# Keys to token rows by the DMA crossbar in two 16-bit planes, in a fused attention and feed-forward layer

**Trace summary.** The page is one execution under the profiler, slowest core; times in us unless marked ns, Lnnn a source line. Parts: engine busy times, 40 slices in busy tenths (PEclk is TensorE's granted clock), DMA queues, the critical chain, the costliest instruction groups (busy, mean ns, idle before and its releaser), DMA issues.

```text
span 1126.3 us, 21615 instructions
## 1 busy us (share of the span) xinstructions
PE 1107.8 (98%) x7975; PEld 662.9 (59%) x7975; DVE 767.1 (68%) x1374; ACT 421.7 (37%) x793; POOL 206.4 (18%) x461
## 2 busy tenths in 40 slices
PE   8899999999999999999999999999999999999998
PEld 4456556565565655656565565655656556565554
DVE  7767678576775767767676775767857677576752
ACT  6641714416143261523516134171441614326131
POOL 2411202122030210302103021120212203021011
PEclk9999999999999999999999999999999999999999
DMA  5101101011010200101011010110101101020010
GB/s 171 34 20 34 42 14 42 19 42 33 14 42 19 54 21 23 48 8 51 19 24 51 5 51 19 33 42 14 42 19 42 33 14 42 19 54 2 9 29 19
DMA packets 62302, 36.84 MB, mean 33 GB/s; under 512 B 38864, under 2 KB 58192, under 8 KB 62288
## 3 DMA queue, kind: packets, MB, share of 16 engines
q1 hardware_dynamic: 62288, 36.66, 11.9%
HBM read 19.86 MB, written 8.39 MB: 25 GB/s over the span
## 4 chain that ended last, share of the span: by engine, by line
issue 67%; PE 16%; POOL 10%; DVE 5%; ACT 1%; POOLq 1%; DVEq 0%; ACTq 0%
PE ffn_ps L483 5%; PE att_ps L326 4%; POOL zc L1074 3%; POOL rs L1088 3%; PE ffn_ps L467 2%; PE s_ps L335 2%; POOL z_low L1079 2%; POOL rs L1085 1%; DVE zc L852 1%; DVE kf L846 1%; DVE qf L846 1%; DVE y L923 1%; POOL s_sb L1120 0%; PE att_ps L440 0%; PE att_ps L502 0%
## 5 line engine op out<-in xcount | busy, mean ns | idle before, releaser
L467 PE MATMUL ffn_ps<-h,w 128*128 128x512 f16 x2048 | 472.5, 379 | 0.0
L467 PEld LDWEIGHTS ffn_ps<-h,w 128*128 128x128 f16 x2048 | 193.1, 98 | 233.1 <-issue 22.0
L914 DVE SCALAR_TENSOR_TENSOR h<-ffn_ps,h 128x512 f16<-128x512 f32 x192 | 128.5, 683 | 147.5 <-ACT h L703 144.6
L703 ACT ACTIVATE h<-ffn_ps 128x512 f16<-128x512 f32 x192 | 110.3, 592 | 243.7 <-PE ffn_ps L467 243.0
L859 DVE TENSOR_TENSOR s_sb<-s_ps,causal 128x1024 f32<-128x1024 f32 x120 | 143.8, 1219 | 26.2 <-PE s_ps L376 26.2
L685 ACT ACTIVATE x1p<-x 128x256 f16<-128x256 f32 x64 | 26.7, 417 | 312.4 <-DVE x L899 312.4
L1085 POOL TENSOR_TENSOR rs<-mv,consts 128x1 f32<-128x1 f32 x64 | 12.5, 195 | 611.7 <-DVE mv L885 611.7
L483 PE MATMUL ffn_ps<-w,h 128*128 128x256 f16 x1024 | 117.1, 273 | 3.5 <-DVE y L923 3.5
L866 DVE RECIPROCAL den<-den 128x256 f32<-128x256 f32 x64 | 111.7, 1745 | 7.2 <-ACT den L675 7.2
L483 PEld LDWEIGHTS ffn_ps<-w,h 128*128 128x128 f16 x1024 | 98.9, 98 | 21.1 <-DVE y L923 7.7
L872 DVE TENSOR_TENSOR attn<-att_ps,den 128x256 f32<-128x256 f32 x64 | 27.2, 425 | 77.9 <-PE att_ps L429 77.9
(11 more groups left out here) (88 smaller groups left out, 1292.6 us busy)
## 6 DMA issues: line engine op xcount, KB each, us to landing
xt_sb<-x_t_dram SPq DMA_DIRECT2D x32, 256.0 KB, 2.8
x_sb<-x_dram SPq DMA_DIRECT2D x64, 128.0 KB, 2.0
out_dram<-y SPq DMA_DIRECT2D x64, 128.0 KB, 1.7
h<-k_dram SPq DMA_DIRECT2D x1, 1024.0 KB, 9.5
x1t<-x1p SPq DMA_TRANSPOSE x64, 2.6
h<-k_dram SPq DMA_DIRECT2D x1, 512.0 KB, 6.2
wk<-wk_t_dram SPq DMA_DIRECT2D x2, 128.0 KB, 2.5
wq<-wq_t_dram SPq DMA_DIRECT2D x1, 256.0 KB, 4.3
```

Source lines behind the costliest of these rows:

```text
L467: mm = pe.matmul(ps[:], w1[:, d, m * P:(m + 1) * P], h1[:, h, d, :], start=(d == 0 and h == 0), stop=(d == FT - 1 and h == 1))
L703: act.activation(to[:, 0, m, :], of, ACT.Relu).then_inc(high_ready.sem, 1)
L914: dve.scalar_tensor_tensor(out=to[:, 1, m, :], in0=of, scalar=0.0, in1=to[:, 0, m, :], op0=ALU.max, op1=ALU.subtract).then_inc(low_ready.s ...
```

**Old kernel.**

| what | value |
|---|---|
| median of three runs | 1128.1 us (1127.52 to 1130.13) |
| the profiled execution: its time, its span | 1128.13 us, 1126.3 us |
| TensorE matmul busy | 1107.8 us, 98% of the span |
| VectorE busy | 767.1 us, 68% |
| ScalarE busy | 421.7 us, 37% |
| GpSimd busy | 206.4 us, 18% |
| granted TensorE clock, mean | 0.998 |
| hardware DMA queue, share of 16 engines | 11.9% |

**Reference program.**

```python
qf, kf = softplus(x @ Wq.T) + 1e-6, softplus(x @ Wk.T) + 1e-6    # by head
kv_t = kv_(t-1) + outer(kf_t, v_t);  z_t = z_(t-1) + kf_t
attn_t = (qf_t . kv_t) / (qf_t . z_t + 1e-6)
x = layernorm(x + attn @ Wo.T)
h = relu(s0 * concat([x, -x]) @ w(k0)) * 2      # 1024 wide, w(k) = +1 or -1
h = relu(s1 * h @ w(k1)) * 2                    # 1024 wide
x = layernorm(x + s2 * h @ w(k2))
```

**Change tried.** In the loop, ScalarE splits the first 384 tokens of `kf` into its two 16-bit halves (`halve_k`), SyncE's queue transposes each group's planes through the crossbar (`turn_k` of SyncE), and ScalarE joins them in `k_tok` (`join_k`). The transposes on TensorE and the copies from PSUM stay in the opening only. In ScalarE's program the splits stand ahead of the fourth exponential, `high_z(b, 1)` moves ahead of the joins and the second `pad_v`, and `keep_x1` moves behind the two `denominator` copies.

```diff
+        KT = (C - 1) * P
+        k_half = sb("k_half", [P, G, 2, KT], U16)
+        kt_half = sb("kt_half", [P, G, 2, C - 1, P], U16)
...
+            def turn_k(b):        # SyncE
+
+                for g in range(G):
+                    sp.wait_ge(k_halved.sem, k_halved.at(b, g + 1))
+                    sp.dma_start_transpose(kt_half[:, g, :, :, :].rearrange("p h c d -> p (h c) d"),
+                                           k_half[:, g, :, :].rearrange("p h t -> p (h t)")).then_inc(kt_in.sem, 16)
...
             for f in range(B - 2):
+                turn_k(f + 1)
                 reload(f + 2)
                 finish_rows(f + 1, f)
+            turn_k(B - 1)
             finish_rows(B - 1, B - 2, last=True)
...
-            def transpose_k(b, n, chunks):        # TensorE
-                pe.wait_ge(feat.sem, feat.at(b, G + n + 1))
-                turn_k(s_ps[:, n, :], chunks)
...
             def scores(b, f, c):
...
-                    pe.wait_ge(kt_ready.sem, kt_ready.at(b, C - 1))
+                    pe.wait_ge(feat.sem, feat.at(b, 2 * G))
...
             def state(b, c):
...
+                pe.wait_ge(kt_ready.sem, kt_ready.at(b, G))
+                sum_kv(c, kv_v)
...
                 if att:
                     project_v(b, 1)
-                    transpose_k(b, 0, (0, 1))
-                    transpose_k(b, 1, (2,))
                 hidden2(f, 0)
...
-            def keep_k(b, n, chunks):        # ScalarE
-                act.wait_ge(kt_full.sem, kt_full.at(b, n + 1))
-                copy_k(s_ps[:, n, :], chunks)
+            def halve_k(b, g):
+
+                act.wait_ge(feat.sem, feat.at(b, g + 1))
+                act.activation(k_half[:, g, :, :],
+                               kf[:, g, 0:KT].bitcast(U16).rearrange("p (t h) -> p h t", h=2),
+                               ACT.Copy).then_inc(k_halved.sem, 1)
+
+            def join_k(b, g):
+                act.wait_ge(kt_in.sem, kt_in.at(b, 16 * G))
+                act.activation(k_tok[:].bitcast(U16).rearrange("p c (g d h) -> p g h c d", g=G, h=2)[:, g],
+                               kt_half[:, g, :, :, :], ACT.Copy).then_inc(kt_ready.sem, 1)
...
                 high(f, 0, 2)
                 if att:
+                    halve_k(b, 0)
+                    halve_k(b, 1)
                     exp(b, 3)
                     log(b, 3)
...
                 high(f, 0, 7)
                 if att:
+                    high_z(b, 1)
+                    join_k(b, 0)
                     pad_v(b, 1)
-                    keep_k(b, 0, (0, 1))
-                    keep_k(b, 1, (2,))
-                    high_z(b, 1)
+                    join_k(b, 1)
                     split_q(b, 0)
                     split_q(b, 1)
-                keep_x1(f)
                 high(f, 1, 0)
                 if att:
                     denominator(b, 0)
                     denominator(b, 1)
+                keep_x1(f)
                 high(f, 1, 1)
```

More of the change, by code:

```diff
@@ L34 @@
 U8 = mybir.dt.uint8
+U16 = mybir.dt.uint16
 P = 128
@@ L186, in layer_kernel @@
         q_full = tally("q_full", G)
-        kt_full = tally("kt_full", 2)
-        kt_ready = tally("kt_ready", C - 1)
+        kt_full = sem("kt_full")
+        k_halved = tally("k_halved", G)
+        kt_in = tally("kt_in", 16 * G)
+        k_kept = sem("k_kept")
+        kt_ready = tally("kt_ready", G)
         s_full = tally("s_full", C)
@@ L357, in turn_k @@
                                           kf[:, g, c * P:(c + 1) * P], ident[:])
-                mm.then_inc(kt_full.sem, 1)
+                mm.then_inc(kt_full, 1)
             def scores(b, f, c):
@@ L395, in state, with sum_kv @@
                     pe.wait_ge(kv_ready.sem, kv_ready.at(b, c))
-                sum_kv(b, c, kv_v)
-            def sum_kv(b, c, ps):
-                pe.wait_ge(kt_ready.sem, kt_ready.at(b, c + 1))
+                pe.wait_ge(kt_ready.sem, kt_ready.at(b, G))
+                sum_kv(c, kv_v)
+            def sum_kv(c, ps):
                 for g in range(G):
@@ L523, in opening @@
                 project_out(0, 0)
-                pe.wait_ge(kt_ready.sem, kt_ready.at(0, 2))
-                sum_kv(0, 0, open_kv)
+                pe.wait_ge(k_kept, 2)
+                sum_kv(0, open_kv)
                 opening_scores(1, 1)
@@ L529, in opening @@
                 pe.wait_ge(kv_ready.sem, kv_ready.at(0, 1))
-                sum_kv(0, 1, open_kv)
+                sum_kv(1, open_kv)
                 project_out(0, 1)
@@ L535, in opening @@
                 pe.wait_ge(kv_ready.sem, kv_ready.at(0, 2))
-                sum_kv(0, 2, open_kv)
+                pe.wait_ge(k_kept, C - 1)
+                sum_kv(2, open_kv)
                 project_out(0, 2)
@@ L670, in copy_k @@
                     act.activation(k_tok[:, c, :], ps[:, i * D:(i + 1) * D],
-                                   ACT.Copy).then_inc(kt_ready.sem, 1)
+                                   ACT.Copy).then_inc(k_kept, 1)
             def denominator(b, g, ps=att_ps):
@@ L718, in opening @@
                 first_weights(0)
-                act.wait_ge(kt_full.sem, kt_full.at(0, 1))
+                act.wait_ge(kt_full, 1)
                 copy_k(ffn_ps[0], (0, 1))
-                act.wait_ge(kt_full.sem, kt_full.at(0, 2))
+                act.wait_ge(kt_full, 2)
                 copy_k(ffn_ps[1], (2,))
@@ L819, in _ @@
             act.sem_inc(z_high_ready.sem, G)
+            act.sem_inc(k_halved.sem, G)
+            act.sem_inc(kt_in.sem, 16 * G)
+            act.sem_inc(kt_ready.sem, G)
             act.sem_inc(z_low_ready.sem, G)
```

**Forecast.** The matrix engine was taken to bound the step; with nothing added reaching it, 1128.1 - 9.8 = 1118.3 us. The prediction was 1118.5 us, range 1116.5 to 1123.5.

**After the run.** The kernel now needs 0.92% less time.

| what | before | after |
|---|---|---|
| median of the runs | 1128.88 us (1127.52 to 1130.13, 4 runs) | 1118.05 us (1117.43 to 1118.38, 4 runs) |
| ratio, 95% interval | | 0.9908, 0.9896 to 0.992 |
| the profiled execution: its time, its span | 1128.13 us, 1126.3 us | 1117.43 us, 1115.6 us |
| TensorE matmul busy | 1107.8 us | 1096.8 us |
| ScalarE busy | 421.7 us | 457.1 us |

The kernel became faster by 10.8 us, or 0.9%. Further runs of the kernel before, beside the experiments, had medians of 1128.01 us (19 runs) and 1128.00 us (13 runs); against these the gain is 10.0 us. First the page of the changed kernel: busy time, share of the span and instructions of the engines that changed, then the granted TensorE clock in 40 slices.

The account below looks back on a forecast made before the run.

Parts of the forecast that it names:

- The sum, 15 x 0.65 = 9.8 us: On the matrix engine, removing six fp32 key transposes, 0.65 us a step, from 15 steps saves 9.8 us.
- the splits fit into the idle time ahead of the fourth exponential: On ScalarE, two splits of 0.8 us each go where the engine idled 1.55 us; the exponential starts about 0.1 us later.
- The joins: On ScalarE, joining the transposed halves takes 1.6 us where the copies took 0.94.
- The crossbar: On the DMA queue, two transposes, half as large again as the residual rows', land about 1.5 us before they are wanted.
- nothing added reaches TensorE: Added ScalarE and DMA work stays hidden; denominators end near 620 us, needed at 621.4, leaving 1118.3 us in all.
- The way to the other side: ScalarE's two-byte, stride-two accesses take 1.6 us each; TensorE waits 2.2 us a step, 1151 us; slower by over 0.2%: 0.11.
- the place of z's high part: In ScalarE's order it moves ahead of the joins, so its product comes earlier; no size given.
- The place of the residual rows: On ScalarE, their 1.07 us copy moves behind the denominators, which therefore end near 620 us, needed at 621.4.

**Why the prediction was right, and which of its terms were off.**

The main cause of the measured outcome: TensorE bounded every step of the loop, with no gap where six fp32 transposes stood, and they held it 0.65 us a step. The change took them out of 15 steps, 9.8 us. With the transposes alone put back on TensorE, the changed kernel took 1128.01 us, beside 1128.01 for the kernel before on the same chip. The forecast was 1118.5 us, and 1118.05 was measured. Work on ScalarE and the DMA queue took the transposes' place, and an order of ScalarE's program that serves TensorE first kept it off TensorE's path.

Point by point:

- **The sum, 15 x 0.65 = 9.8 us, was right.** In the traces the first state product of the loop and its last lie 1039.8 - 71.4 = 968.4 us apart before and 1029.1 - 69.8 = 959.3 after, with 14 steps between: 9.1 us, 0.65 a step. The Trainium skill, "TensorE: Matmul & The Clock Gate", Part 4, has about 275 ns for a 128x128 bf16 PE-mode transpose in one kernel's context; the records of the fp32 ones here agree for a single one, 272 to 273 ns. An estimate that takes that page's figure as the time each holds the engine would be 15 x 6 x 0.275 = 24.8 us, and the traces refute it as a cost: six in a row move the next matmul by 0.65 us, 0.108 each, as their records overlap.
- **That a part of the difference lies elsewhere was not seen.** The spans of the two profiled executions differ by 10.7 us, 0.9 more than the loop's 9.8. In the opening, from 36 to 39 us, the granted clock was 0.51 in the profiled execution before and 1.00 in the one after, and the loop's first feed-forward matmul started at 50.83 against 49.91 us, 0.92 later. The same work of the opening, from TensorE's restart at 34.67 us before and 35.02 after to a matmul at 43.57 and 42.72, took 8.90 us before and 7.70 after. It is the same code in both, and the clock is not tied to a side: it was 1.00 in the kernel before with ScalarE's new order alone, and 0.60 in the changed kernel with the old order. So the 0.9 us is not the change's. The medians point the same way: further runs of the kernel before had medians of 1128.01 us (19 runs) and 1128.00 (13), and against these the gain is 10.0 us, beside the 10.8 against the four runs with 1128.88.
- **That the splits fit into the idle time ahead of the fourth exponential was right.** They take 0.85 us each, 1.58 together, in a hole of 1.55; 0.8 each was forecast.
- **The joins were undersized.** They were put at 0.8 us each like the splits; one takes 1.056 us, and two in a row 1.97 where 1.6 was forecast. This did not reach the end: the denominator copies ended 1.76 us before TensorE wanted them, where 1.4 was forecast. One gain stood against the longer joins. ScalarE's waits for the V projection fell from 21.4 us in the loop to 4.5, as z's high part and the first join now stand where it waited.
- **The crossbar was oversized.** The issues of 768 two-byte columns hold the queue 1.25 us, not half as much again as the 1.19 for 512, and the data land after 2.8 us, so the keys were there 3.1 us before the first join, where 1.5 was forecast. The Trainium skill, "DMA: Bandwidth & Descriptors", DMA Transpose (X-bar), limits the element to two bytes, which bears on why fp32 keys travel as two planes here; no run of this case tried a four-byte one.
- **That nothing added reaches TensorE was right.** With the splits, crossbar transposes and joins taken out of the loop altogether, ScalarE's busy time fell by 45.7 us and the kernel took 1117.73 us, 0.3 less than 1118.05 and within the spread; the loop, from its first state product to its last, took 959.2 us with them out and 959.3 with them in.
- **The way to the other side, two-byte strided work at half the rate and 1151 us, did not happen.** A split took 0.85 us and a join 1.056, not 1.6. That way also had a slip in its sum: four operations of 0.8 us more each bring the denominators from 620 to 623.2 us at most, not 623.6.
- **What the place of z's high part is worth was not priced.** The prediction named it in half a sentence, as making z's product earlier. With z's second high part put behind the joins, as in the old order, the kernel took 1130.14 us, 12.1 more: in all 15 steps TensorE waited for z's low part, which GpSimd makes from the high one, and lost 0.78 us each time. That is more than the transposes gave. The forecast rested on this move without a number for it.
- **The place of the residual rows mattered less than the room it was given in the prediction.** With their copy alone put back ahead of the denominators the kernel took 1118.76 us, 0.7 more, and the trace shows a loss in the loop's first step only: 0.93 us there, where the denominator copies have 0.64 us to spare in the changed kernel, and none in the other 14; a step in the middle of the loop has 1.76. With both parts of the old order back the kernel took 1133.36 us, a loss of 15.3, 2.5 more than 12.1 + 0.7: VectorE's first reciprocal then ends too late, the state copy behind it comes late in all 15 steps, and TensorE loses another 0.23 us each time. With either part alone this does not happen in the steps that repeat. The new order in the kernel before was worth nothing (1127.96 us beside 1128.01).

So the gain has one cause and one condition: TensorE's 0.65 us a step, and an order of ScalarE's program in which its added work falls behind what feeds TensorE next.

**What to carry to other kernels.**

Where one engine runs without a gap, work taken off it is worth its pitch in the timeline (here 0.108 us for a transpose whose record says 0.273), not its mean duration. An engine busy 41% of the time can take such work only where its program has a hole or slack behind it; look for what it feeds to the bounding engine next, put that first, and work out each hand-over to a tenth of a microsecond. A delay that is nearly free by itself can cost beside another, so test the pair as well. And look at the first step of a loop by itself: it can have less slack than the steps that repeat (here 0.64 us against 1.76).

**What the runs showed of the hardware.**

- ScalarE split 768 two-byte elements a partition, read at a stride of four bytes, in 0.85 us. That is as the fp32 operations of this kernel would have it (0.63 us for 512 and 1.07 for 1024 give 0.85 for 768). The join of as many, read without a gap and written at a stride of four bytes from a four-dimensional pattern, takes 1.056 us. What makes the difference of 0.2 us was not tried.
- A crossbar transpose from the SyncE queue held it 1.19 us for 512 two-byte columns and 1.25 for 768, and landed 2.6 and 2.8 us after its issue (medians).
- The granted clock fell to its lower level, 1.2 GHz, for 3 to 3.5 us of the opening in three of the eight traces (0.51, 0.53 and 0.60 as the mean of 36 to 39 us), and stayed at 1.00 in the five others. An idle time of TensorE of 1.71 us had ended shortly before, at 34.67 us, in the trace before, and one as long in the trace after, at 35.02, where the clock did not fall.
